# Gates kept in SBUF ahead of their strips, one ring of six PSUM banks, and u's copies on VectorE

**Trace summary.** One profiled execution on the slowest core, in us unless ns is written; L12 is line 12 of the kernel. 1 busy time (PEld: TensorE's weight loads), 2 busy tenths in 40 slices (PEclk: granted clock), 3 DMA queues, 4 the chain that ended last, 5 costly groups with the idle time before them and its releaser, 6 DMA issues.

```text
span 121.0 us, 2241 instructions; the slowest of 8 cores (120.6 to 121.6 us)
## 1 busy us (share of the span) xinstructions
PE 107.5 (89%) x720; PEld 61.8 (51%) x720; DVE 77.5 (64%) x290; ACT 56.2 (46%) x220; POOL 29.9 (25%) x62
## 2 busy tenths in 40 slices
PE   5657988889799999999999999999999999999910
PEld 4445755455445577448455464323343335679800
DVE  1840669478996397885958584206999300989871
ACT  4625757855868497959699495020200001010000
POOL 2001005005004003104009386802444200043122
PEclk9999999999999999999999999999999999999997
DMA  2899999999999999999994000500000000000301
GB/s 78 174 281 263 304 338 294 354 334 286 255 295 301 353 381 293 236 365 322 329 315 164 0 0 0 173 3 0 5 0 0 3 0 0 5 0 0 130 0 43
DMA packets 10411, 20.19 MB, mean 167 GB/s; under 512 B 1056, under 2 KB 4128, under 8 KB 10400
## 3 DMA queue, kind: packets, MB, share of 16 engines
q1 hardware_dynamic: 10256, 19.99, 52.9%
q10 hardware_dynamic: 144, 0.07, 0.2%
HBM read 19.53 MB, written 0.52 MB: 166 GB/s over the span
## 4 chain that ended last, share of the span: by engine, by line
PE 73%; DVE 7%; issue 5%; DMA 4%; ACT 4%; POOL 3%; SPq 1%; POOLq 1%; DVEq 0%
PE acc L526 24%; PE acc L573 17%; PE wt L508 10%; PE kt L549 10%; PE gate L518 7%; DMA v_sb<-in_v 4%; ACT gate L615 2%; PE kt L496 2%; POOL rstd L878 2%; DVE k_sb L743 1%; DVE k_sb L735 1%; ACT u_both L625 1%; ACT k_sb L641 1%; PE kt L542 1%; PE wt L583 1%
## 5 line engine op out<-in xcount | busy, mean ns | idle before, releaser
L526 PE MATMUL acc<-k_sb,z_sb 128*64 128x512 f32 x128 | 30.8, 604 | 0.2 <-POOL z_sb L858 0.2
L743 DVE SCALAR_TENSOR_TENSOR k_sb<-k_sb,gate 128x512 f32<-128x512 f32 (+3 forms) x40 | 23.8, 605 | 9.7 <-ACT gate L615 8.7
L735 DVE TENSOR_TENSOR k_sb<-v_sb,wt 128x512 f32<-128x512 f32 (+3 forms) x34 | 19.6, 590 | 8.9 <-PE wt L508 8.8
L615 ACT ACTIVATE gate<-gate 128x512 f32<-128x512 f32 (+3 forms) x40 | 20.7, 528 | 9.3 <-PE gate L518 9.2
L641 ACT ACTIVATE k_sb<-kt 128x256 f32<-128x256 f32 (+1 forms) x71 | 23.4, 346 | 3.0 <-PE kt L549 2.7
L508 PE MATMUL wt<-ident,v_sb 128*128 128x128 f32 x112 | 19.3, 297 | 3.0 <-DMA v_sb<-in_v 2.4
L573 PE MATMUL acc<-v_sb,u_both 128*64 128x512 f32 (+1 forms) x128 | 21.3, 487 | 0.0
L549 PE MATMUL kt<-ident,k_sb 128*128 128x128 f32 x113 | 17.9, 278 | 0.0
L508 PEld LDWEIGHTS wt<-ident,v_sb 128*128 128x128 f32 x112 | 14.2, 152 | 6.8 <-DMA v_sb<-in_v 2.8
L518 PE MATMUL gate<-u_both 128*128 128x512 bf16 (+3 forms) x40 | 14.2, 373 | 2.9 <-DVE k_sb L743 2.1
L549 PEld LDWEIGHTS kt<-ident,k_sb 128*128 128x128 f32 x113 | 13.1, 141 | 5.6 <-ACT k_sb L641 4.2
(11 more groups left out here) (74 smaller groups left out, 96.1 us busy)
## 6 DMA issues: line engine op xcount, KB each, us to landing
v_sb<-in_v SPq DMA_DIRECT2D x21, 512.0 KB, 13.7
v_sb<-in_v SPq DMA_DIRECT2D x20, 256.0 KB, 7.6
k_sb<-in_w SPq DMA_DIRECT2D x3, 512.0 KB, 14.0
k_sb<-in_x SPq DMA_DIRECT2D x1, 512.0 KB, 3.3
v_sb<-in_v SPq DMA_DIRECT2D x2, 128.0 KB, 6.2
z_sb<-in_x SPq DMA_DIRECT2D x2, 128.0 KB, 10.8
z_sb<-in_x SPq DMA_DIRECT2D x1, 256.0 KB, 13.9
out_x<-k_sb SPq DMA_DIRECT2D x1, 256.0 KB, 2.1
```

Of the source, the lines that this page charges most:

```text
L526: mm = pe.matmul(acc[C * h:C * (h + 1), pair, :], z_sb[:, place(m), :], k_row(m, 2 * pair + h), start=(m == 0), stop=True, skip_group_chec ...
L615: act.activation(ap, ap, ACT.Sigmoid).then_inc(gate_ready, 1)
L735: v.tensor_tensor(out, rows, other, ALU.add).then_inc(s_ready, 1)
L743: v.scalar_tensor_tensor(out=dst, in0=dst, scalar=0.5, in1=gate[:, s % 2, 0:strip_width(m, c)], op0=ALU.mult, op1=ALU.mult, accum_out=row_ ...
```

**Timings so far.**

| what | value |
|---|---|
| median of 3 runs | 123.8 us (122.91 to 124.36) |
| time of the profiled execution | 123.68 us |
| its span, slowest core | 121.6 us (all cores 120.6 to 121.6) |
| TensorE, VectorE, ScalarE, GpSimd busy | 107.5, 77.5, 56.2, 29.9 us |
| share of the chain that ended last | TensorE 73%, VectorE 7%, DMA 4%, ScalarE 4% |
| granted TensorE clock, mean of each core | 0.954 (the slowest core) to 0.996 |
| moved by DMA | 20.19 MB |

**Computes.**

```python
# x: (8, 2048, 64), adj: (8, 2048, 2048), U: (2048, 16), float32
def layer_one(x, W, U, w_scale):
    Ws = 0.5 * (W + swapaxes(W, -1, -2))
    K = Ws * sigmoid(U @ U.T)[None]
    d = rsqrt(maximum(K.sum(-1), 1e-12))
    K = K * d[:, :, None] * d[:, None, :]
    return w_scale * einsum('bnm,bmc->bnc', K, x)

def layer_two(nodes, edges):
    A = edges + eye(N)
    return einsum('bij,bjd->bid', A, nodes) / A.sum(2, keepdims=True)

x = layernorm(x + layer_one(x, adj, U, w_scale))
x = layernorm(x + layer_two(x, adj))
```

**Patch.** Gates: for a strip whose mirrored blocks are transposed, ScalarE now writes the sigmoid to SBUF, to the place where K's strip will lie, and VectorE's sum goes back into the PSUM bank of the transposed blocks; the second pass multiplies the two into the strip. For loaded strips the gate stays in its bank and the sum in SBUF, as before. The three pairs of banks become one ring of six, handed out in TensorE's order, and a bank is free when its last reader is done with it. The copies of u's transposed splits go from ScalarE to VectorE. Two tiles of W are loaded in place of three, and group 4's strips (26 and 27) are transposed. The orders of layer one are new, with many gates ahead of the strips. Eleven matmuls run ahead of all others instead of eight.

```diff
--- before.py
+++ after.py
@@ -151,7 +151,7 @@
 
 
 
-LOADED_GROUPS, LOADED_COLS = (4, 5, 6), NC_ - 1
+LOADED_GROUPS, LOADED_COLS = (5, 6), NC_ - 1
 LOADED_TILES = [(g, LOADED_COLS) for g in LOADED_GROUPS]
 LOADED_STRIPS = [n for n, (m, c) in enumerate(STRIPS) if (group_of(m), c) in LOADED_TILES]
 TURNED_STRIPS = [n for n in range(NS) if n not in LOADED_STRIPS]
@@ -193,46 +193,46 @@
 
 
 PE_ORDER = """
-    strip0 stat0 strip1 move1 move0 gate0 move2 stat1 strip2 move3 turn0.1 gate1 gate2 stat3 strip3 gate3 stat2
-    strip4 gate4 strip5 strip6 gate5 turn0.2 turn1.2 prod0.1 turn0.6 gate6 strip7 turn0.5 strip8 gate7 gate8
-    prod0.0 strip9 gate9 turn0.4 turn0.8 strip10 strip11 gate10 gate11 turn0.3 prod1.0 strip12 gate12 turn0.7
-    strip13 gate13 own2 gate14 strip14 turn1.4 gate15 strip15 prod1.1 turn1.5 gate16 turn1.6 gate17 turn1.3
-    strip16 strip17 turn1.8 prod3.0 prod2.1 prod2.0 gate18 strip18 own3 turn3.4 gate19 strip19 turn2.3 turn1.7
-    gate20 strip20 strip21 gate21 turn2.4 strip22 prod3.1 turn2.5 strip23 turn2.7 gate22 gate23 strip24 strip25
-    turn2.6 gate24 gate25 own4 prod4.1 prod4.0 prod5.1 gate26 turn3.5 turn3.8 gate27 prod5.0 turn2.8 gate28
-    turn3.7 gate29 strip28 turn3.6 strip29 prod6.1 prod7.1 own5 gate30 turn5.6 gate31 turn4.5 prod7.0 turn4.6
-    turn4.7 gate32 strip32 prod6.0 strip33 gate33 gate34 turn4.8 turn5.7 gate35 prod8.1 prod8.0 prod9.1 gate36
-    own6 turn5.8 strip36 gate37 strip37 turn6.7 turn6.8 strip38 gate38 prod10.0 prod11.1 own7 gate39 turn7.8
-    strip39 own8 prod10.1 prod11.0 prod9.0 prod13.0 prod12.0 prod14.0 prod15.0 prod12.1 y0 prod15.1 prod14.1
-    prod13.1 layer0.0 layer1.0 y1 layer2.0 layer3.0 layer0.1 layer1.1 layer4.0 layer5.0 layer2.1 layer6.0
...
+    move0 stat0 move1 move2 move3 gate0 strip0 gate1 gate2 gate3 gate4 gate5 stat1 gate6 turn0.2 stat2 strip1
+    gate7 gate8 strip2 gate9 gate10 gate11 gate12 strip3 gate13 strip4 gate14 gate15 strip5 turn1.2 gate16
+    turn0.1 strip6 stat3 prod0.1 strip7 gate17 strip8 prod0.0 strip9 turn0.8 gate18 turn0.3 own2 gate19 strip10
+    strip11 gate20 prod1.1 gate21 turn1.7 turn0.4 turn0.5 gate22 strip12 gate23 turn1.8 turn0.6 strip13 gate24
+    turn0.7 strip14 strip15 turn1.5 turn1.6 gate25 gate26 prod1.0 gate27 turn1.3 turn1.4 strip16 gate28 gate29
+    strip17 prod3.0 prod2.0 turn2.3 strip18 strip19 turn3.4 prod3.1 turn2.4 strip20 own3 strip21 prod2.1 turn2.7
+    turn2.6 strip22 turn2.5 turn2.8 strip23 strip24 strip25 own4 prod4.1 prod5.1 strip26 turn3.7 turn3.6 turn3.8
+    strip27 prod4.0 turn3.5 strip28 strip29 gate30 gate31 prod5.0 prod7.1 prod7.0 prod6.1 prod6.0 gate32 own5
+    turn4.5 strip32 turn4.6 strip33 gate33 turn5.8 turn4.8 turn5.7 turn5.6 own6 gate34 gate35 prod9.1 prod9.0
+    prod8.0 prod8.1 gate36 gate37 gate38 strip36 turn4.7 turn6.7 strip37 turn6.8 strip38 strip39 own7 prod11.1
+    prod10.1 turn7.8 gate39 own8 prod11.0 prod13.0 prod10.0 prod12.0 prod15.0 prod14.0 prod15.1 y0 prod14.1
+    prod13.1 prod12.1 layer0.0 layer1.0 y1 layer2.0 layer3.0 layer0.1 layer1.1 layer4.0 layer5.0 layer2.1
...
 ACT_ORDER = """
-    stack1 stat0 move1 move0 gate0 move2 stat1 move3 gate1 turn0.1 gate2 gate3 gate4 stat3 stat2 gate5 turn0.2
-    turn1.2 turn0.6 gate6 gate7 turn0.5 gate8 turn0.4 gate9 gate10 gate11 turn0.8 gate12 turn0.3 gate13 turn0.7
-    gate14 gate15 own2 turn1.4 turn1.5 turn1.6 gate16 turn1.3 turn1.8 gate17 gate18 own3 turn3.4 gate19 turn2.3
-    turn1.7 gate20 gate21 turn2.4 turn2.5 gate22 gate23 turn2.7 gate24 turn2.6 gate25 own4 gate26 turn3.5 gate27
-    turn3.8 turn2.8 gate28 gate29 turn3.7 turn3.6 own5 gate30 turn5.6 turn4.5 gate31 turn4.6 gate32 turn4.7
-    gate33 gate34 turn4.8 gate35 turn5.7 own6 gate36 turn5.8 gate37 turn6.7 turn6.8 gate38 own7 gate39 turn7.8
-    own8 y0 y1 out0 out1 out2 out3 store0
+    stack1 gate0 gate1 gate2 gate3 gate4 gate5 gate6 turn0.2 gate7 gate8 gate9 gate10 gate11 gate12 gate13
+    gate14 gate15 turn1.2 gate16 turn0.1 gate17 turn0.8 gate18 turn0.3 own2 gate19 gate20 gate21 turn1.7 turn0.4
+    turn0.5 gate22 gate23 turn1.8 turn0.6 gate24 turn0.7 turn1.5 turn1.6 gate25 gate26 gate27 turn1.3 turn1.4
+    gate28 gate29 turn2.3 turn3.4 turn2.4 own3 turn2.7 turn2.6 turn2.5 turn2.8 own4 turn3.7 turn3.6 turn3.8
+    turn3.5 gate30 gate31 gate32 own5 turn4.5 turn4.6 gate33 turn5.8 turn4.8 turn5.7 turn5.6 own6 gate34 gate35
+    gate36 gate37 gate38 turn4.7 turn6.7 turn6.8 own7 turn7.8 gate39 own8 y0 y1 out0 out1 out2 out3 store0
 """
 DVE_ORDER = """
-    strip0 k0 strip1 strip2 k1 strip3 k2 k3 degree0 strip4 strip5 k4 strip6 k5 strip7 k6 strip8 k7 k8 strip9
-    degree1 k9 strip10 k10 strip11 k11 strip12 k12 strip13 k13 strip14 k14 strip15 k15 degree2 strip16 strip17
...
+    move0 stat0 move1 move2 strip0 move3 k0 stat1 strip1 stat2 k1 strip2 k2 strip3 k3 strip4 degree0 k4 strip5
+    k5 strip6 stat3 k6 strip7 strip8 k7 k8 degree1 strip9 k9 strip10 strip11 k10 k11 strip12 k12 strip13 k13
+    strip14 strip15 k14 k15 degree2 strip16 strip17 k16 k17 strip18 strip19 k18 k19 strip20 strip21 k20 k21
+    degree3 strip22 k22 strip23 k23 strip24 strip25 k24 k25 strip26 k26 strip27 k27 degree4 strip28 strip29 k28
...
@@ -246,8 +246,10 @@
 
 
 
-TURNS = [u for u in PE_STEPS if u[0] in ("move", "stat", "turn", "own")]
+TURNS = [u for u in PE_STEPS if u[0] in ("turn", "own")]
 TURN_NO = {u: n for n, u in enumerate(TURNS)}
+SPLITS = [u for u in PE_STEPS if u[0] in ("move", "stat")]
+SPLIT_NO = {u: n for n, u in enumerate(SPLITS)}
 
 
 def copies_of(u):
@@ -260,6 +262,14 @@
 def turned_for(g):
 
     return max([COPIES_BEFORE[TURN_NO[u] + 1] for u in TURNS if u == ("own", (g,)) or u[0] == "turn" and u[1][1] == g], default=0)
+
+
+
+
+BANKS = 6
+BANK_USES = [u for u in PE_STEPS if u[0] in ("move", "stat", "strip", "gate", "turn", "own")]
+BANK = {u: n % BANKS for n, u in enumerate(BANK_USES)}
+HELD_BEFORE = {u: BANK_USES[n - BANKS] for n, u in enumerate(BANK_USES) if n >= BANKS}
 
 
 PRODUCT_NO = {u[1]: n for n, u in enumerate(u for u in PE_STEPS if u[0] == "prod")}
@@ -303,7 +313,7 @@
 
 U_PARTS = [(0, G), (G, NB)]
 SPLIT_STEPS = 8
-WARM_UP = 8
+WARM_UP = 11
 STACKS = ((0, 3), (3, 3), (6, 2))
 
 
@@ -336,17 +346,15 @@
         last = sb("last", [P, NB])
 
         acc = ps("acc", [P, PAIRS, CW])
-        wt = ps("wt", [P, 2, CW])
-        gate = ps("gate", [P, 2, CW])
-        kt = ps("kt", [P, 2, CW])
+        banks = ps("banks", [P, BANKS, CW])
 
 
         u_stat, u_move = u_both[:, 0:N], u_both[:, N:2 * N]
         z1 = u_both[:, 0:NB * Z1 * 2].bitcast(F32).rearrange("p (n c) -> p n c", c=Z1)
         x1 = z1[:, :, 1:Z1]
-        y2_bank = [acc[:, 0, :], acc[:, 1, :], gate[:, 0, :], kt[:, 0, :]]
-        yn2_bank = [wt[:, 0, :], wt[:, 1, :], gate[:, 1, :], kt[:, 1, :]]
-        yn_bank = [wt, gate]
+        y2_bank = [acc[:, 0, :], acc[:, 1, :], banks[:, 2, :], banks[:, 4, :]]
+        yn2_bank = [banks[:, 0, :], banks[:, 1, :], banks[:, 3, :], banks[:, 5, :]]
+        yn_bank = [banks[:, 0:2, :], banks[:, 2:4, :]]
 
         def quad(i, j):
             at = QUADS[(i, j)] * QUAD
@@ -391,6 +399,8 @@
         gate_ready = sem("gate_ready")
         s_ready = sem("s_ready")
         k_ready = sem("k_ready")
+        split_turned = sem("split_turned")
+        split_kept = sem("split_kept")
         kt_ready = sem("kt_ready")
         kt_kept = sem("kt_kept")
         deg_ready = sem("deg_ready")
@@ -484,7 +494,24 @@
                 passed[semaphore.name] = value
                 pe.wait_ge(semaphore, value)
 
-        def pe_split(pe, n, part, k):
+        def bank_of(*u):
+            return banks[:, BANK[u], :]
+
+        def pe_bank_free(pe, u):
+
+            if u not in HELD_BEFORE:
+                return
+            kind, what = HELD_BEFORE[u]
+            if kind in ("move", "stat"):
+                pe_wait(pe, split_kept, SPLIT_NO[(kind, what)] + 1)
+            elif kind in ("turn", "own"):
+                pe_wait(pe, kt_kept, COPIES_BEFORE[TURN_NO[(kind, what)] + 1])
+            elif kind == "strip" or what[0] in LOADED_STRIPS:
+                pe_wait(pe, k_ready, what[0] + 1)
+            else:
+                pe_wait(pe, gate_ready, what[0] + 1)
+
+        def pe_split(pe, part, k):
 
             pe_wait(pe, ident_made, 3)
             u_part = next(i for i, (first, end) in enumerate(U_PARTS) if first <= k * G < end)
@@ -492,30 +519,30 @@
                 pe_wait(pe, u_split, (u_part + 1) * SPLIT_STEPS)
             else:
                 pe_wait(pe, u_stacked, (u_part + 1) * len(STACKS))
+            pe_bank_free(pe, (part, (k,)))
+            bank = bank_of(part, (k,))
             for q in range(G):
-                t = pe.matmul(kt[:, n % 2, q * P:(q + 1) * P],
+                t = pe.matmul(bank[:, q * P:(q + 1) * P],
                               cat[part][:, k * G + q, :, :].rearrange("p t r -> p (t r)"), ident_b,
                               start=True, stop=True)
-            t.then_inc(kt_ready, 1)
+            t.then_inc(split_turned, 1)
 
```

(92 more changed lines are left out.)

**Forecast.** TensorE was taken to bound the kernel from 38.55 us to layer two's end at 109 us, with slack before; 2.5 - 0.9 + 1.3 = 2.9 us off gave 120.9 us, range 118.4 to 123.5 us.

**Effect.** The kernel now needs 2.6% less time.

| | before | after |
|---|---|---|
| median | 124.08 us (122.91 to 124.46, 4 runs) | 120.50 us (120.38 to 120.69, 4 runs) |
| ratio, 95% interval | | 0.974 [0.969, 0.979] |
| span of the profiled execution, slowest core | 121.6 us | 118.8 us |

What follows compares the result with a forecast made beforehand.

Steps and rivals of the forecast that it cites:

- The main cause: Layer one: 12 gates of 0.21 us leave the stretch TensorE bounds for its earlier slack, 2.5 us off, net 1.6 us.
- the eight added transposes: TensorE: strips 26 and 27 are now transposed instead of loaded, two times 0.44 us, adding 0.9 us.
- The second term: Start of block 2 and 3 products: gates made ahead let VectorE's second pass run sooner, 1.3 us off.
- u's copies: Eight copies, 4.4 us, move from ScalarE to VectorE, which had 9.2 us idle between 10 and 40 us.
- VectorE's passes over the strips: On VectorE: the passes keep their size, since each still has one operand in PSUM.
- The 512 KB of W less: Loads end 1.6 us sooner at 313 GB/s, but no transfer binds there, so nothing is gained.
- The way to the other side: Banks held until VectorE's second pass hold TensorE up by some 4 us: 125.4 us; chance of slower 0.10.

**Why the prediction was right on the time, and wrong on one cause.**

The kernel took 120.50 us in place of 124.08, ratio 0.974 [0.969, 0.979]; 120.9 us had been forecast, within 118.4 to 123.5.

**The main cause, as forecast: gates made while TensorE has nothing else to do.** The argument was that TensorE bounds the kernel from 38 us on and has slack before, so that twelve gates of 0.21 us moved from behind the first product of block 3 to ahead of it take 2.5 us off, and the eight added transposes give 0.9 us back: net 1.6 us. The way from that product to layer two became 1.5 us shorter (46.9 to 45.4 us on core 5; 1.1 to 2.2 us over the cores). With those twelve gates alone put back it became 47.9 us, 2.5 us more, and most of the gain was gone: the kernel took 0.996 [0.991, 1.000] of the time before. In their place TensorE stood idle for tiles, 5.1 us in place of 1.6 us. The count behind the 2.5 us was a little off: three of the twelve gates are narrower than 512 columns, so they make 2.2 us, and one turn, of two transposes and 0.2 us, left the stretch with them. The 0.9 us of the added transposes were not measured by a run of their own; 2.2 and 0.2 less 0.9 us fit the 1.5 us.

**The second term: right in size by luck, wrong in cause.** The products of block 3 were to start 1.3 us sooner, because gates stand ready for VectorE's second pass and ScalarE is rid of u's copies. They start 1.4 us sooner (37.97 to 36.56 us on core 5). What brings that is mostly TensorE's pace at the start. Before, its transposes from 6 to 17.5 us took 341 to 422 ns by core, after 274 ns on every core; on the slowest core of before the granted clock from 10 to 20 us was 0.59, which is for much of the stretch the level of 1.2 GHz in place of 2.4. With the old kernel and its old orders, and sixteen warm-up matmuls (those that run ahead of all other work) in place of eight, seven of eight cores started these products at 35.9 to 36.9 us, as the changed kernel does (36.3 to 37.4 us). And with every gate of the changed kernel put back beside its strip, the two cores that kept the fast pace started them at 35.7 and 36.5 us. The prediction read the 0.59 and said that it stretches the work there, but took it for slack to be filled and not for a cost that the change removes. The three added warm-up matmuls have no term in its sum; without them the changed kernel took 121.39 us, ratio to before 0.978 [0.972, 0.983], with one fast core of eight.

**Why warm-ups alone did not bring it.** They took the old kernel from 123.74 to 122.95 us, ratio 0.994 [0.990, 0.997]. In the profiled execution one core of eight stood idle for 3.05 us for its second tile, its granted clock from 10 to 20 us was 0.66, it started the products at 38.8 us and set the time. The changed order gives TensorE the splits and the first gates there, work that needs no tile: from 5 to 18 us it waits for no tile on any core, where every core of the kernel before waited 1.9 to 3.8 us. Neither half is enough. With eleven warm-ups all eight cores of the changed kernel held 274 ns, of the old kernel three were fast, and of the changed kernel with its gates beside their strips two. The Trainium skill (TensorE: Matmul & The Clock Gate, "HAM oscillation — how this bites in real kernels") describes such a case: TensorE that waits for transfers between bursts of matmuls falls back to half its clock and starts the next burst slow. This trace agrees on the fall but not on its moment: the four transposes right behind the wait of 3.05 us still took 0.66 us, and four from 13.72 us on took 1.06 us.

**The sum against the time.** 1.5 and 1.4 us make 2.9 us, and they fit the spans: over the runs of the ratio the slowest core's span fell from 121.6 to 118.8 us, the median core's from 120.7 to 118.1. The ratio gives 3.3 us of 124.08. Some 0.2 us more fell outside the spans (1.9 to 1.7 us from the span to the time); the rest is not accounted for.

**u's copies** were counted as room made on ScalarE. With them put back there, the kernel took 120.16 us, ratio 0.971 [0.965, 0.978]: no part of the gain. On VectorE one takes 681 ns, on ScalarE it took 596. VectorE's passes over the strips kept their size, as forecast: over 512 columns the sum took 684 ns before and 693 after, the second pass 686 and 686.

**The 512 KB of W less** were counted as nothing. No run isolates them. The sentence that no transfer binds there does not hold for the new kernel, whose chain follows a tile that lands at 43 us. But that tile was issued at 27.2 us, and the part of W left out was issued at 36.3 us in the kernel before, behind it; that makes a part in that wait unlikely, but no run excludes it.

**The way to the other side**, VectorE's second pass holding TensorE up because a strip's bank in the ring is kept until that pass, did not come about, and no run shows its price. On the slowest core of the changed kernel gates wait 0.5 us for second passes; in the old one they waited 1.8 us. With every gate back beside its strip the kernel took 125.33 us, ratio 1.012 [1.007, 1.017]. That is close to the 125.4 us named for this rival, by chance: it is another kernel, its 3.8 us of waits for second passes are those of two turns for their own strips of K, and 4 us more than the forecast of 120.9 are 124.9 us and not 125.4.

**What to carry to other kernels.**

Look in the stretch where the bounding engine waits for loads for work of its own that needs no load, and move it there, as far as the place of its result allows. What counts is the work taken out of the stretch that the engine bounds: count it by its real widths, at the duration on the chain. Price a low granted clock as a cost of its own: compare the mean of the same instruction early and late in the trace, on every core, and see what TensorE waits for ahead of the slow part. Where the slowest core sets the time, a remedy that works on seven cores of eight is worth little: sixteen warm-ups took 1.2 us from the median core and 0.4 us from the slowest.

**What the runs showed of the hardware that was not expected.**

The granted clock of a stretch can read 1.00 while TensorE runs at half pace. Core 5 of the kernel before shows, in its stretch from 10 to 20 us and in its timeline:

```profile
10.00:20.00 10.00, 8.38 (x54) 6.24 (x52) 5.70 (x15) 6.62 (x14) 0.81 (x2) 1.00 1.01 287
```

```profile
12.91 1.06 PE L508 MATMUL wt<-ident,v_sb 128*128 128x128 f32 x4
...
18.38 0.60 PE L508 MATMUL wt<-ident,v_sb 128*128 128x128 f32 x4
```

Four transposes in 1.06 us are what the core with sixteen warm-ups and a record of 0.66 took for them at 13.72 us, while four later ones on core 5 take 0.60 us. The duration of one known form is the surer witness.
